# Stage ends of a twelve-layer decoder kernel: semaphores cleared by ranges, one meeting of the engines in place of two

## The diff under test

`clear` is new. It clears sorted semaphore numbers by unbroken ranges, one instruction for each range. `stage` now gives every semaphore a name of its own with a running number. When it leaves the block (and so the one meeting that is left), it gives back the semaphores of the stage before (`g.spent.close()`), lets POOL clear its own, and keeps them as `g.spent` until the next stage has ended. So two stages in a row never use the same numbers, and the second meeting is gone.

```diff
+def clear(nc, numbers):
+
+    numbers = sorted(numbers)
+    first = 0
+    for i in range(1, len(numbers) + 1):
+        if i == len(numbers) or numbers[i] != numbers[i - 1] + 1:
+            nc.gpsimd.sem_clear(range(numbers[first], numbers[i - 1] + 1))
+            first = i
+
 @contextmanager
 def stage(g, names):
 
     nc = g.nc
-    with ExitStack() as ctx:
-        sems = [ctx.enter_context(nc.semaphore(n)) for n in names.split()]
-        with nc.Block() as block:
-            yield (block, *sems)
-        for s in sems:
-            nc.gpsimd.sem_clear(s)
-        nc.all_engine_barrier()
+    ctx = ExitStack()
+    g.count += 1
+    sems = [ctx.enter_context(nc.semaphore(f"{n}_{g.count}")) for n in names.split()]
+    with nc.Block() as block:
+        yield (block, *sems)
+    g.spent.close()
+    clear(nc, [s.num for s in sems])
+    g.spent = ctx
...
     g = Core()
-    g.nc = nc
+    g.nc, g.spent = nc, ExitStack()
```

## The computation

```python
x = _layernorm(x + _L0_attn_ref(x, ...), axis=-1)      # chunked causal linear attention, 16 heads
x = _layernorm(x + _L0_xattn_ref(x, ctx_2048, ...))    # grouped attention with rotary angles
x = _layernorm(x + _L0_ffn_ref(x, ...))                # ternary weights
x = _layernorm(x + _L1_attn_ref(x, ...))               # selective state space scan
...
x = _layernorm(x + _L3_attn_ref(x, ...))               # exponential decay recurrence
x = _layernorm(x + _L3_xattn_ref(x, ctx_2048, ctx_2048, ...))
x = _layernorm(x + _L3_ffn_ref(x, ...))                # quantised gated block
return x
```

## Where the time went without the edit

| | us |
|---|---|
| median of 3 runs | 1889.9 (1889.07 to 1891.07) |
| span of the profiled execution, first to last instruction | 1892.9 |
| PE busy | 1564.6 |
| DVE busy | 1301.8 |
| ACT busy | 1045.0 |
| POOL busy | 582.9 |

### One profiled run, no edit

One profiled execution on the slowest core, in us unless ns is written; L12 is line 12 of the kernel. 1 busy time (PEld: TensorE's weight loads), 2 busy tenths in 40 slices (PEclk: granted clock), 3 DMA queues, 4 the chain that ended last, 5 costly groups with the idle time before them and its releaser, 6 DMA issues. The chain is left out here.

```text
span 1892.9 us, 26858 instructions
## 1 busy us (share of the span) xinstructions
PE 1564.6 (83%) x8957; PEld 937.6 (50%) x8965; DVE 1301.8 (69%) x2648; ACT 1045.0 (55%) x2072; POOL 582.9 (31%) x511
## 2 busy tenths in 40 slices
PE   6967899999999788899989779775899878547925
PEld 3643466666677553556563356662222335225613
DVE  3666867667676453888658559537999857755867
ACT  2113555556554324898747748425898832607825
POOL 0204543131310000898625130003992000324620
PEclk9879999999999999899989879897555589768968
DMA  5000000000000100111015240008999910010000
GB/s 219 25 6 28 1 1 0 1 1 0 1 1 1 48 17 24 45 45 46 23 40 113 46 114 2 26 17 217 156 181 187 183 30 1 7 65 25 2 0 23
DMA packets 213689, 93.08 MB, mean 49 GB/s; under 512 B 205968, under 2 KB 206992, under 8 KB 211888
## 3 DMA queue, kind: packets, MB, share of 16 engines
q1 hardware_dynamic: 213408, 90.97, 20.7%
q10 hardware_dynamic: 144, 0.40, 0.1%
HBM read 39.36 MB, written 1.11 MB: 21 GB/s over the span
## 5 line engine op out<-in xcount | busy, mean ns | idle before, releaser
L1080 POOL TENSOR_TENSOR ss_u<-dx,b_rows 128x512 f32<-128x512 f32 x128 | 158.9, 1275 | 238.7 <-POOLq L188 222.9
L775 ACT ACTIVATE gq_p<-gq_s,gq_bias,gq_rq 128x512 f32<-128x512 f32 x128 | 98.5, 773 | 119.0 <-DVE gq_bias L845 118.9
L2138 ACT ACTIVATE qc_p<-qc_s,qc_bias,sq 128x1024 int16<-128x1024 f32 x128 | 154.1, 1204 | 18.2 <-DVE qc_bias L2104 7.9
L1162 DVE TENSOR_TENSOR_SCAN ss_h<-ss_decay,ss_u 128x512 f32<-128x512 f32 x128 | 146.5, 1204 | 23.9 <-PE ss_ht L1120 16.5
L2102 DVE TENSOR_REDUCE qc_mx<-qc_s 128x1 f32<-128x1024 f32 x128 | 155.4, 1214 | 5.6 <-PE qc_s L2037 5.4
L708 POOL TENSOR_TENSOR gq_xw<-gq_x,weights 128x512 f32<-128x512 f32 x48 | 67.8, 1413 | 296.1 <-ACT gq_x L735 295.4
L2037 PE MATMUL qc_s<-kT,qT 64*128 64x512 bf16 x256 | 130.8, 617 | 13.6 <-ACT qc_p L2138 6.3
L1134 PE MATMUL ss_acc<-ss_hc,consts 128*128 128x512 f32 x256 | 130.7, 594 | 0.0
L643 PE MATMUL gq_s<-gq_KT,gq_QT 128*128 128x512 f32 x256 | 122.0, 599 | 3.6 <-ACT gq_p L775 3.6
L665 PE MATMUL gq_o<-gq_pT,gq_V 128*128 128x256 f32 x512 | 121.2, 379 | 1.4 <-DVE gq_pT L879 1.4
L842 DVE TENSOR_REDUCE gq_mx<-gq_s 128x1 f32<-128x512 f32 x128 | 88.2, 691 | 44.0 <-PE gq_s L643 43.6
(11 more groups left out here) (611 smaller groups left out, 3740.7 us busy)
## 6 DMA issues: line engine op xcount, KB each, us to landing
b_rows<-b_rows SPq DMA_DIRECT2D x16, 512.0 KB, 3.6
weights<-in_weights SPq DMA_DIRECT2D x1, 6152.0 KB, 17.1
weights<-in_weights SPq DMA_DIRECT2D x1, 5248.0 KB, 16.7
weights<-in_weights SPq DMA_DIRECT2D x1, 3072.0 KB, 9.8
weights<-in_weights SPq DMA_DIRECT2D x2, 1155.0 KB, 5.6
weights<-in_weights SPq DMA_DIRECT2D x1, 2156.0 KB, 7.6
qc_pT<-qc_p SPq DMA_TRANSPOSE x128, 3.4
weights<-in_weights SPq DMA_DIRECT2D x1, 1410.0 KB, 9.0
```

Of the source, the lines that this page charges most:

```text
L775: nc.scalar.activation(pr[c % 2][:, t, :], sc[t][:, :], ACT.Exp, bias=bias[:, c, t:t + 1], scale=rq[b % 2][:, t, u:u + 1], accum_out=sm[:, ...
L1080: nc.gpsimd.tensor_tensor(u_in[i % 3][:, :], dx[:, m, hf * HT:hf * HT + HT], rows.rows[c % 2][:, n % rows.NEACH, :], ALU.mult).then_inc(in ...
L1162: nc.vector.tensor_tensor_scan(h[group % 2][:, m, :], decay[i % 2][:].rearrange("p b t -> p (b t)"), u_in[i % 3][:, :], 0.0, ALU.mult, ALU ...
L2138: nc.scalar.activation(pi[i % R][:, :], sc[i % 3][:, :], ACT.Exp, bias=bias[:, i:i + 1], scale=sq[:, t, h:h + 1], accum_out=sm[:, i:i + 1] ...
```

## On the chip

The kernel now needs 1.7% less time.

| | before | after |
|---|---|---|
| median | 1889.9 (5 runs, 1889.07 to 1891.07) | 1857.63 (5 runs, 1856.02 to 1861.17) |
| ratio, 95% interval | | 0.9833 (0.982 to 0.9847) |
| span of the profiled execution | 1892.9 | 1855.1 |
| its mean granted clock | 0.862 | 0.871 |

The change makes the kernel 32.3 us, 1.7%, faster; forecast were 33.5 us and 1856.4. The median lies 1.2 us from the forecast. The span of the profiled execution fell by more, from 1892.9 to 1855.1, that is by 37.8 us, where 33.5 was forecast as well (to 1859.4). Of the 37.8, 34.1 lay between first and second releases; 3.9 is work inside the stages that ran shorter this time, and the clears at the program's end take 0.4 back. The experiments and the part on the prediction come back to it.

What follows compares the result with a forecast made beforehand. No single engine bounds the 26 serial stages; standstills between them were targeted. Removing 34.2 us, less 0.3, 0.3 and 0.1, gives 33.5 us: 1889.9 - 33.5 = 1856.4 us, range 1850 to 1863.

Steps and rivals of the forecast that it cites:

- What is removed: At every stage end, the time between the two meetings' releases goes: 32.0 us of waits plus 2.2 us, sum 34.2 us.
- The check beside it: Removed time counted another way: 414 clears x 0.064 = 26.5 us plus 26 bare meetings x 0.26 = 6.8, together 33.3 us.
- What is added: After each release POOL clears 43 ranges and starts its next stage later, 2.8 us over the program; 0.1 us counts.
- The bound for a range that takes as long as its single clears: POOL up to 2.9 us late where it opens stages, and the program's end: at most some 4 us in all.
- What doesn't come back: Savings lost: 0.3 us at the first stage end, 0.3 at the last, 0.1 for POOL; sum won 33.5 us.
- The rule on branches: Engines jumping to the next stage stall for a fetch outside held pages; would undo most gain, but rows showed none.
- rival (d): Instruction fetches after meetings, 1.2 us each: at all 25, 30 us lost, 1886.5 us; at half, 1871; chance 0.04.
- The carrying over from span to median: Profiled span, 1892.9 us, lay 3.0 above the 1889.9 median; this difference was carried over to the forecast.
- rival (b): Profiling makes meeting steps dearer: 1859.5 to 1866 us; sign: 0.3 us gaps, medians gaining less than the profile; chance 0.12.
- Rival (c): Behind meetings, shorter standstills bring TensorE's full clock back earlier, some 10 us as a bound: 1846.5 to 1853.5 us; chance 0.10.

Runs made afterwards that it cites:

- the bare second meeting: Changed kernel with a second all-engine meeting put back at each stage end, ahead of the clears: 1866.28 us, 7.3 us slower than the changed kernel on the same chip.
- the shifted kernels: Changed kernel with four or eight bare meetings more at the second stage's end: 1856.17 and 1857.42 us with four, 1855.28 us with eight.

## Afterwards

### Why the prediction was right, point by point

**What is removed.** Right, and it is nearly all of the result. The 32.0 us of SyncE's second wait plus 26 short pieces were the right sum: 34.1 us between the releases by the events' own times, where I had 34.2. It was luck which profile I had: in the two later ones of the same kernel the single clears took 44 ns and 36.9 us lay there, so the same sum would have given some 36 us and a time near 1854. The check beside it, 33.3, came out near for a partly wrong reason: it priced the bare meeting at 0.26 us, and the bare second meeting measured 0.38.

**What is added.** Right in size, 43 ranges. POOL's late start costs nothing that can be measured: even with single clears, 2.5 us late, the stage that it opens did not grow by more than 0.4 us. The bound for a range that takes as long as its single clears was too wide; the dearest took 240 ns for 38 semaphores.

**What doesn't come back.** The first stage end gave nothing, as forecast: the second stage, until the first weights have come, took 3.4 us in place of 2.9. The end: 0.5 us lie behind the last release, not 1.8, so 1.3 us are won, where I had 1.4.

**The rule on branches, and rival (d).** Hardly seen. Every stage begins 0.12 to 0.17 us behind the release, with one meeting as with two, at 35 us as at 1071. q8's fetches are 73 as before and q14's 58 in place of 64. But at one stage end a jump was slow, the one at 930.5 us with 0.9 us of standstill:

```profile
L195 DVEq COMPARE_BRANCH  x1: 41/41/41, 929.8 to 929.8; - x1
L195 DVEq DRAIN  x1: 101/101/101, 930.3 to 930.3; - x1
```

DVE's DRAIN starts 0.46 us behind its branch. The slow jump is in all four profiles that have one meeting and no further ones, and in none of the ten others: there, and at every other end, no DRAIN stands more than 0.17 us behind its branch. In those four an instruction packet of q14 starts 0.4 us behind the release, and in the ten others none within 1 us of it. That looks like rival (d), at one end in 25 and with 0.4 us, not the 1.2 at which I priced it; that the fetch is the cause is not shown. The rule of the Trainium skill (Runtime: NRT & Kernel Launch, Instruction fetch mechanics) speaks of targets outside the pages held, and no run here shows which targets those are, so it is neither confirmed nor refuted; at 24 of 25 ends no stall of a fetch is seen.

**The carrying over from span to median.** This was the weak step. I took the 3.0 us by which the span lay over the median as something that profiles add. The 1856.4 does not hang on it, since the 33.5 us were taken off the median itself; the forecast span and the price of rival (b) do. The span was to be 1859.4 and was 1855.1, 4.3 us off. The later runs give time and span of the same execution: 1856.92 and 1855.1 after, 1894.16 and 1891.9 for the kernel before profiled again. The time is 1.8 to 2.3 us *above* the span. So the first profile of before was of a long execution, some 5 us above the median, by its insides (1851.5, against 1847.8 and 1844.7 in its other profiles).

**Rival (c), the clock.** It took part with both signs, as the forecast had it, but by more than the 3 us that I gave it for one execution. Seven microseconds lie between the insides of three profiles of the same kernel before, two between those of the changed kernel. They go with the half clock: inside the stages, by the clock record of the traces, it was granted for 499, 484 and 474 us in the three of before (insides 1851.5, 1847.8 and 1844.7), and for 478, 498 and 491 us in those of the changed kernel (1847.6, 1849.7 and 1848.2). A part comes back in each profile: the long stage of the earlier trace rows took 491.5 to 491.7 us in all three profiles before, with 3.4 us at half clock in it, and 492.2 to 493.1 after, with 6.8 to 7.0 us. In the first profile after, the half-clock stretch from 134.0 to 144.2 us reaches 3.6 us into it; in the kernel before, the stretch in that place ended ahead of it. Here is its row of the first profile after, clock 0.99 where it was 1.00:

```profile
140.60:633.80 493.20, 472.38 (x1984) 314.16 (x1984) 339.58 (x695) 262.01 (x565) 141.82 (x100) 0.99 0.01 3
```

The scan stage (`ss` names, from 743 us) grew from 186.2 to 186.5 us to 187.8 to 188.0, with the same amount of half clock; what made it longer I did not find. The stage behind it became 1.3 us shorter, its 3.4 us at half clock gone. The projection paid back 1.7. In the sum the insides are alike, 1848.0 in the mean of three before and 1848.5 after.

**What stays open.** Won by the medians were 32.3, 30.0 and 31.9 us on three occasions, for 33.5 forecast. The missing 1.2 to 3.5 us are within what the insides differ from run to run (the timed runs of before reach from 1884.1 to 1894.7); whether they are the two long stages' 3 us less the projection's 1.7 or chance stays open. Rival (b), that the profile makes sequencer steps dearer than they are, is not excluded, and its sign in the forecast (gaps of 0.3 us, and a gain of the medians under that of the profile) is what came: the three spans of before are 35.2 us above the three of the changed kernel in the mean, 1891.2 against 1856.0. The profiled executions point the same way. Those of before lay 5.3, 4.1 and 1.3 us above the median of their timed runs, those of the changed kernel within 0.7. The bare meetings too are 10.0 us in the profile and 7.3 by the medians. Three profiles of each are few, and no run here measures these steps without a profile. So that the serial time between the releases is the cause is shown, by the runs that took away or put back its parts; how much of the profile's 34 to 37 us is real is known to some 5 us.

No version came out clearly ahead of the changed kernel. Single clears without a second meeting are as fast; the shifted kernels' medians of 1855.3 to 1857.4 stand against runs of it from 1855.4 to 1861.2 us.

### What to carry to other kernels

Look for waits in which all engines stand at once. They show in no busy share; one row of the wait view of an otherwise idle engine at the *second* of two meetings is their sum, and it comes off the end almost in full. Work of one engine between two meetings costs all five, so take the meeting away first; making that work shorter is then worth nothing that could be measured here. What it needs is that a stage never uses numbers that are still to be cleared. `g.spent` makes sure of it. In the program as built the numbers were apart already before the change, other than the description of the kernel before has it: they go round, 106, 107, then 108 to 113, 114 to 119 and so on, and no stage took a number of any of the three stages before it. The profile agrees: each of the first 17 stage ends after has a single clear, so its numbers lay in one piece. And where an allocator does take the lowest free numbers, the holding back is what keeps it right. And before a profile's span is set against a median, profile the same kernel more than once: one to a few microseconds here were the execution, not the kernel.

### What the runs showed of the hardware that was not expected

Clearing a range of semaphores takes 48 ns for one, 138 for 19, 157 for 24 and 240 for 38 (38 by the built program; that stage's other four have a range of their own): some 5 ns for each. Two or four cost no more than one (45 and 47 ns). A single clear took 38 ns in one profile of the kernel before and 44 in its two others, with 2.7 us more between the releases of all stage ends. A meeting of five engines costs 0.33 to 0.38 us when nothing stands between it and the one before (2.66 us for eight, 10.0 for 26).

TensorE's granted clock fell or did not fall behind the same 1.3 us standstill in two executions of one program, twice over, which made the stage 2.3 and 3.9 us longer; four or eight meetings more, put ahead of the first matmul, moved such stretches about and cost nothing that shows in the median.
